# Attention with a mixture of experts: each chunk's tokens are routed and scattered inside the attention

### What does this kernel compute?

```python
x = x + _L0_conv_ref(_ln_c(x), w_qkv, w_proj, temperature)   # 8 heads of 32, 4096 tokens, softmax attention
t = _to_tokens(x)                                            # (4096, 256)
t = t + _L0_ffn_ref(_ln_t(t), router_w, w1, w2, w3)
...
def _L0_ffn_ref(x, router_w, w1, w2, w3):                    # 8 experts, hidden size 682
    flat = x.reshape(-1, C)
    probs = jax.nn.softmax(flat @ router_w.T, axis=-1)
    topk_probs, topk_idx = jax.lax.top_k(probs, 2)
    topk_probs = topk_probs / (jnp.sum(topk_probs, axis=-1, keepdims=True) + 1e-09)
    ...
    h = jax.nn.silu(h1) * h3                                 # h1, h3: flat times w1, w3 of the expert
    y = jnp.einsum('neh,ech->nec', h, w2)
    out = jnp.einsum('ne,nec->nc', gates, y)
```

### What was edited?

Each chunk's tokens are routed during a half of the attention one and a half chunks later. The logits come out of the projection's own matmuls, since the router's weights stand beside the projection's. VectorE takes over two bank copies of every half from ScalarE and runs the routing's small operations between its additions. In exchange 8 steps of a half instead of 6 are summed by DMAs, each in two pieces of 512 KB with a chain of their own. GpSimd scatters each token's row twice into a region of its expert in DRAM, so that the listing disappears and the experts' stage reads each tile by one plain DMA. The large tiles share memory across stages. The weights are loaded as soon as the last chunk's scores and values are done, and split beside and behind the routing of the last chunk.

```diff
-    AT_TAKE, AT_TOTAL, AT_DENS, AT_DEN = 1, 8, 10, 11
-    AT_INVERT, AT_TURN, AT_NORM = 12, 15, 16
-    AT_PROJ, AT_X1, AT_STAT = (18, 20, 23, 25), (22, 27), 29
-    DMA_TILES = (5, 9, 13, 17, 22, 26)
+    AT_TAKE, AT_TOTAL, AT_DENS, AT_DEN = 1, 8, 10, 13
+    AT_INVERT, AT_TURN, AT_NORM = 14, 17, 18
+    AT_PROJ, AT_X1 = (20, 23, 26, 29), (21, 24, 27, 30)
+    AT_STAT, AT_AGGR, AT_ROOT, AT_LOGIT, AT_EXP, AT_FIRST, AT_SECOND, AT_COUNT = 0, 3, 7, 10, 15, 14, 17, 20
+    AT_RANK, AT_ROW, AT_SLOT = 22, 24, 27
+    AT_AGAIN = 7
+    DMA_TILES = (3, 7, 10, 14, 17, 20, 24, 27)
+    PIECES = 2
+    PH = HALF // PIECES
...
+    def routed(hf):
+        return (hf - 3) // 2 if hf % 2 and hf >= 3 else None
...
+                sp.wait_ge(scored, 2 * STEPS)
+                sp.wait_ge(pv_done, STEPS)
+                for e in range(E):
+                    for m, w_v in ((2 * e, w1_v), (2 * e + 1, w3_v)):
+                        sp.dma_start(WX[:, m + AHEAD], w_v[:, e]).then_inc(wx_in[m], 16)
+                sp.wait_ge(totalled, HALFS)
+                sp.wait_ge(padded, 1)
+                for e in range(E):
+                    sp.dma_start(W2X[:, 2 * e + 1:2 * e + 3].rearrange("p m k c -> p (m k) c")[:, 0:HC - 1], w2[e, 0:(HC - 1) * P, :].rearrange("(k p) c -> p k c", p=P)).then_inc(w2_in[e], 16)
+                    sp.dma_start(W2X[0:HL, 2 * e + 2, HK - 1, :], w2[e, (HC - 1) * P:H, :]).then_inc(w2_in[e], 16)
...
+                def scatter(n, i):
+                    g.wait_ge(again if i else placed, n + 1)
+                    if n == 0:
+                        g.wait_ge(pads, 32)
+                    for t in range(TW):
+                        g.indirect_dma_start(xrows[:, :], bass.IndirectOffsetOnAxis(slot[:, i, t:t + 1], 0), xn[:, t], None).then_inc(scat1 if i else scat0, 16)
...
                     for k, t in enumerate(DMA_TILES):
                         i = hf * NT + t
-                        if k:
-                            g.wait_ge(dma_sum, 16 * (hf * ND + k))
-                        elif hf:
-                            g.wait_ge(whole, 16 * hf)
-                        g.wait_ge(expd, 2 * i + 2)
-                        if k:
-                            g.dma_start(flat(dsums[:]), flat(Pb[i % NP]), accum_op=ALU.add).then_inc(dma_sum, 16)
-                        else:
-                            g.dma_start(dsums[:], Pb[i % NP]).then_inc(dma_sum, 16)
+                        for a in range(PIECES):
+                            part = slice(a * PH, (a + 1) * PH)
+                            if k:
+                                g.wait_ge(dma_sum[a], 16 * (hf * ND + k))
+                            elif hf:
+                                g.wait_ge(whole, 16 * PIECES * hf)
+                            g.wait_ge(expd, 2 * i + a + 1)
+                            if k:
+                                g.dma_start(flat(dsums[:, part]), flat(Pb[i % NP][:, part]), accum_op=ALU.add).then_inc(dma_sum[a], 16)
+                            else:
+                                g.dma_start(flat(dsums[:, part]), flat(Pb[i % NP][:, part])).then_inc(dma_sum[a], 16)
+                        if k == 2 and hf >= 4 and hf % 2 == 0:
+                            scatter(hf // 2 - 2, 1)
+                    if routed(hf) is not None:
+                        scatter(routed(hf), 0)
                     if hf < LAST:
-                        g.wait_ge(dma_sum, 16 * ND * (hf + 1))
                         g.wait_ge(v_sum, VH * (hf + 1))
-                        g.dma_start(flat(sums[:, hf % 2]), flat(dsums[:]), accum_op=ALU.add).then_inc(whole, 16)
-                g.wait_ge(dma_sum, 16 * HALFS * ND)
+                        for a in range(PIECES):
+                            part = slice(a * PH, (a + 1) * PH)
+                            g.wait_ge(dma_sum[a], 16 * ND * (hf + 1))
+                            g.dma_start(flat(sums[:, hf % 2, part]), flat(dsums[:, part]), accum_op=ALU.add).then_inc(whole, 16)
+                scatter(NW - 2, 1)
+                for a in range(PIECES):
+                    g.wait_ge(dma_sum[a], 16 * HALFS * ND)
+                g.wait_ge(totalled, HALFS)
+                g.memset(W2X[:, 2::2, HK - 1, :], 0.0).then_inc(padded, 1)
+                scatter(NW - 1, 0)
+                scatter(NW - 1, 1)
...
+                def rank(n):
+                    pe.wait_ge(counted, n + 1)
+                    to = ps[:, bank(0), 0:TW * E]
+                    pe.matmul(to, before[:], both[:].rearrange("p t e -> p (t e)"), start=True, stop=False)
+                    pe.matmul(to, ones[:], cm[:].rearrange("p t e -> p (t e)"), start=False, stop=True).then_inc(last_ps, 1)
...
+                w_hi(0)
+                w_hi(1)
+                w_hi(2)
+                for t in range(TW):
+                    x1_copy(NW - 1, t)
+                s.wait_ge(x1_ready, TW * NW)
+                s.dma_start(x1_v[:, (NW - 1) * TW:, :], x1s[:, :, E:E + C]).then_inc(x1_out, 16)
+                w_hi(3)
+                spread_logits(NW - 1)
+                for m in range(4, 2 * E):
+                    w_hi(m)
+                for m in range(2 * E):
+                    w2_hi(m)
...
+                def take(hf):
+                    v.wait_ge(pv_done, (hf + 1) * NT)
+                    if hf:
+                        v.wait_ge(att_t, hf)
+                    else:
+                        v.wait_ge(dumped[2], 16)
+                    v.tensor_copy(att, ps[:, bank(hf % 2)]).then_inc(att_copied, 1)
+                def take_dens(hf):
+                    v.wait_ge(totalled, hf + 1)
+                    if hf:
+                        v.wait_ge(den_ps, hf)
+                    v.tensor_copy(dens, ps[:, bank(hf % 2)]).then_inc(dens_copied, 1)
...
+                def statistics(n, t):
+                    v.wait_ge(x1_ready, TW * n + t + 1)
+                    chain(v.bn_stats(st[:, t], x1s[:, t, E:E + C]))
+                def aggregate():
                     for t in range(TW):
-                        v.bn_stats(st[:, n * TW + t], x1s[:, t, :]).then_inc(stat, 1)
+                        chain(v.bn_aggr(mv[:, t], st[:, t]))
+                    chain(v.tensor_scalar(var[:], mv[:, :, 1], EPS_T, None, ALU.add))
...
+                def logits(n):
+                    chain(v.tensor_tensor(lg[:], x1s[:, :, 0:E], x1s[:, :, LG:LG + E], ALU.add))
+                    chain(v.tensor_tensor(lg[:], lg[:], rs[:].broadcast_to(B3), ALU.mult))
+                    chain(v.tensor_reduce(best[:, :, 0], lg[:], X, ALU.max))
+                    if n:
+                        v.wait_ge(expo, n)
+                    v.tensor_tensor(lg[:], lg[:], best[:].broadcast_to(B3), ALU.subtract).then_inc(dist, 1)
+                def one_hot(to):
+                    chain(v.tensor_reduce(top[:, :, 0], eq[:], X, ALU.max))
+                    chain(v.tensor_tensor(to, eq[:], top[:].broadcast_to(B3), ALU.is_equal))
+                def first_choice(n):
+                    v.wait_ge(dist, n + 1)
+                    chain(v.scalar_tensor_tensor(eq[:], lg[:], 0.0, rev_b, ALU.is_equal, ALU.mult))
+                    one_hot(oh[:, 0])
+                def second_choice(n):
+                    v.wait_ge(expo, n + 1)
+                    chain(v.tensor_reduce(best[:, :, 0], ex[:], X, ALU.add))
+                    chain(v.scalar_tensor_tensor(ex[:], oh[:, 0], -2.0, ex[:], ALU.mult, ALU.add))
+                    chain(v.tensor_reduce(best2[:, :, 0], ex[:], X, ALU.max))
+                    chain(v.tensor_tensor(eq[:], ex[:], best2[:].broadcast_to(B3), ALU.is_equal))
+                    chain(v.tensor_tensor(eq[:], eq[:], rev_b, ALU.mult))
+                    one_hot(oh[:, 1])
+                def count(n):
+                    chain(v.tensor_tensor(both[:], oh[:, 0], oh[:, 1], ALU.add))
+                    for t in range(TW - 1):
+                        ins = v.tensor_tensor(cm[:, t + 1], cm[:, t], both[:, t], ALU.add)
+                        if t < TW - 2:
+                            chain(ins)
+                    ins.then_inc(counted, 1)
+                def gates(n):
+                    a = slice(n * TW, (n + 1) * TW)
+                    chain(v.scalar_tensor_tensor(best[:], best[:], 1e-9, best2[:], ALU.mult, ALU.add))
+                    chain(v.tensor_scalar(best[:], best[:], 1.0, None, ALU.add))
+                    chain(v.reciprocal(best[:], best[:]))
+                    chain(v.tensor_copy(gate[:, 0, a], best[:, :, 0]))
+                    chain(v.tensor_tensor(gate[:, 1, a], best2[:, :, 0], best[:, :, 0], ALU.mult))
+                def rows(n):
+                    if n:
+                        v.wait_ge(scat1, 16 * TW * n)
+                    else:
+                        v.wait_ge(pads, 32)
+                    for t in range(TW):
+                        v.tensor_scalar(xn[:, t, 0:C], x1s[:, t, E:E + C], mv[:, t, 0:1], rs[:, t], ALU.subtract, ALU.mult).then_inc(xn_ready, 1)
+                def slots(n):
```

(158 more changed lines are left out.)

593 lines of the change are left out of this document (222 added, 371 removed).

### What does the profiler show before the change?

The page is one execution under the profiler, slowest core; times in us unless marked ns, Lnnn a source line. Parts: engine busy times, 40 slices in busy tenths (PEclk is TensorE's granted clock), DMA queues, the critical chain, the costliest instruction groups (busy, mean ns, idle before and its releaser), DMA issues. The chain is left out here.

```text
span 1873.4 us, 43703 instructions
## 1 busy us (share of the span) xinstructions
PE 1714.0 (91%) x17326; PEld 856.8 (46%) x17327; DVE 1423.2 (76%) x1547; ACT 1263.9 (67%) x1617; POOL 258.2 (14%) x313
## 2 busy tenths in 40 slices
PE   7995999999999999999999999673599999999994
PEld 3542333433333334334333343372467667766762
DVE  4765999899899998998998989648844455555456
ACT  4764999999999999999999999442322222222222
POOL 2110000011001000000000010000023322223320
PEclk9997999999999999999999999855599999999995
DMA  4563755665655656565656556394001111111118
GB/s 149 181 193 98 201 131 129 134 134 128 145 121 127 148 131 130 128 139 128 137 122 144 122 131 141 75 385 136 9 32 39 42 39 42 39 39 39 39 39 272
DMA packets 83266, 221.77 MB, mean 118 GB/s; under 512 B 11566, under 2 KB 50046, under 8 KB 68658
## 3 DMA queue, kind: packets, MB, share of 16 engines
q0 software_dynamic: 26688, 151.91, 34.7%
q1 hardware_dynamic: 56434, 67.78, 11.3%
HBM read 70.50 MB, written 25.56 MB: 51 GB/s over the span
## 5 line engine op out<-in xcount | busy, mean ns | idle before, releaser
L705 ACT ACTIVATE Pb<-ps 128x1024 f32<-128x1024 f32 x732 | 706.5, 1219 | 39.5 <-PE ps L572 37.7
L788 DVE TENSOR_TENSOR sums<-sums,Pb 128x2048 f32<-128x2048 f32 x276 | 632.5, 2292 | 48.6 <-ACT Pb L705 23.4
L572 PE MATMUL ps<-Q,K 98*32 98x512 f16 x8192 | 573.5, 382 | 24.7 <-PEq L141 18.5
L572 PEld LDWEIGHTS ps<-Q,K 98*32 98x32 f16 x8192 | 186.9, 95 | 515.2 <-issue 234.0
L588 PE MATMUL ps<-Pb,V 128*32 128x512 f32 x2928 | 379.1, 594 | 0.0
L705 ACT ACTIVATE late<-ps 128x1024 f32<-128x1024 f32 x292 | 293.6, 1218 | 9.8 <-PE ps L572 9.0
L1216 ACT ACTIVATE hT<-ps 128x512 f16<-128x512 f32 (+1 forms) x142 | 61.9, 488 | 341.6 <-PE ps L1168 341.6
L1161 PE MATMUL ps<-WX,xt 128*128 x1704 | 273.0, 309 | 11.2 <-issue 9.3
L788 DVE TENSOR_TENSOR sums<-sums,late 128x2048 f32<-128x2048 f32 x108 | 247.5, 2292 | 19.8 <-ACT late L705 9.9
L1244 DVE TENSOR_TENSOR hT<-ps,hT 128x512 f16<-128x512 f32 (+1 forms) x142 | 72.6, 553 | 192.9 <-ACT hT L1216 192.9
L1161 PEld LDWEIGHTS ps<-WX,xt 128*128 128x128 f16 x1704 | 147.4, 97 | 132.5 <-issue 31.8
(11 more groups left out here) (212 smaller groups left out, 1392.0 us busy)
## 6 DMA issues: line engine op xcount, KB each, us to landing
dsums<-Pb POOLq DMA_DIRECT2D x67, 1024.0 KB, 7.3
dsums<-late POOLq DMA_DIRECT2D x29, 1024.0 KB, 7.5
sums<-dsums POOLq DMA_DIRECT2D x15, 1024.0 KB, 7.2
wst<-in_w POOLq DMA_DIRECT2D x16, 682.0 KB, 6.1
WX<-in_w SPq DMA_DIRECT2D x16, 682.0 KB, 11.7
Y<-expert_out SPq DMA_DIRECT2D x16, 512.0 KB, 8.8
K<-kl SPq DMA_DIRECT2D x96, 64.0 KB, 2.0
Q<-q_dram SPq DMA_DIRECT2D x168, 32.0 KB, 1.8
```

Source lines behind the costliest of these rows:

```text
L572: m = pe.matmul(ps[r * D:(r + 1) * D, score_banks(h) + b], K8[0:KR, f * HALF + j, t * P + r * D:t * P + (r + 1) * D], Q8[0:KR, f, j, :], s ...
L705: s.activation(Pb[i % NP][:, 2 * a:2 * a + 2], ps[:, at:at + 2], ACT.Exp).then_inc(expd, 1)
L788: v.tensor_tensor(sums[:, hf % 2], sums[:, hf % 2], Pb[i % NP], ALU.add).then_inc(v_sum, 1)
```

### How long did it take before?

| | us |
|---|---|
| time, median of 3 (lowest, highest) | 1875.62 (1875.06, 1875.81) |
| profiled execution, its own time | 1875.47 |
| its span | 1873.4 |

### Faster or slower?

Slower: a run takes 1.2% more time than it did.

The change took 1896.53 us (median of 4, 1892.69 to 1902.04), the kernel before on the same chip 1875.36: a ratio of 1.0115, 95% interval 1.0088 to 1.0142. It is slower, 64.5 us above the forecast of 1832 and outside its range. The profiled execution took 1902.04 us, the longest of the four, with a span of 1900.3; the four scatter over 9.4 us, those of before over 0.8.

The account below looks back on a forecast made before the run. The attention was taken to be bound by TensorE, busy 1021.65 of 1050 us, and the stretch behind it by VectorE's and the loads' chain. 1875.6 - 54 (saved there) + 10 (attention's extra cost) = 1832 us, range 1816 to 1858.

Parts of the forecast that it names:

- Behind the attention: Stretch from the last half's denominators to the first gather, 153 us: first fetch near 1296 instead of 1350.4, 54 us saved.
- One small term: Behind the attention, VectorE waits for the first weight load ahead of the denominators, some 4 us.
- The step that failed: In the attention, stalls, a slightly wider projection and phase A's additions cost an estimated 10 us in all.
- The strongest rival: Attention's DMAs: nine 7.3 us transfers fill a half, each runs 5 us longer, about 1900 us; slower was given 0.06.

### Why was the prediction wrong?

**The main cause.** Each chunk of the attention is two halves, an even and an odd one, and a chunk is routed in an odd half. There VectorE has more to do than the half lasts: 66.6 us without one wait, where TensorE's rhythm is 60.4 us before the change. With some 40 small routing operations a chunk left out, VectorE needs 58.8 us there and the kernel takes 1854.13 us instead of 1896.53: 42 us. The second cause is the stores of the rows: GpSimd issues eight indirect stores a chunk in two bursts of four, 8 to 10 us each, in the queue that also issues the DMA sums. With the rows stored by SyncE to fixed places instead, the kernel takes 1879.64 us, 17 us less. With both, 1834.83 us.

**How a late VectorE stops TensorE.** VectorE's last addition of the routed half comes late, and the DMA that merges the two sums goes out 7 to 9 us ahead of its use instead of 12. It takes 6.6 to 8.1 us to land, and the next half's first DMA sum waits for it. That sum holds a buffer which ScalarE needs seven steps later, so ScalarE stops for 2.4 to 5.5 us, and TensorE behind it. With the burst in the middle of the next half comes a second such wait, of 2.9 to 7.6 us. In three of six chunks TensorE stood still at that time for another reason as well, 1.6 to 3.6 us: the chunk's input shares memory with the rows, so its load goes out only when the second burst has landed. With the rows stored by SyncE both of these went, but for waits of ScalarE of 1.4 to 2.1 us. ScalarE waited 51 us for DMAs between 300 and 1200 us, before not at all.

**Behind the attention: right in the main.** The forecast was that loads and splits of the weights start 30 us earlier, that the listing goes, and that the first fetch comes some 54 us sooner. From the last denominators to the first fetch it went from 152.8 to 90.9 us, 62 us less. The 16 splits of w2 took 34 us, against 33 foretold. One small term came out by luck: VectorE was to wait some 4 us for the first weights, and it waited 4.6 us, but for the stored rows of a chunk to land.

**The step that failed: the attention's extra cost of 10 us.** It measured 82 us: 13 up to the first total (TensorE's product that sums a half's denominators), 61 over 14 halves, 8 in the last. The step put VectorE at 123 of 131 us a chunk and the odd half overfull by some 2 us, and gave stalls, a wider projection and phase A's additions 10 us together. VectorE's added work was sized right: some 3 us more a chunk by the forecast, and 124.8 instead of 121.5 us as measured. What it was set against was not, and three things in it were off.
- A chunk lasts 126.2 us, 60.4 + 65.8, not 131. The 131 was the attention's stretch divided by eight, which holds its start and end too, and the short half is the one that gets the routing. So the odd half was overfull by 6 us, not by 2.
- An addition occupies VectorE for 2.40 us from start to start when another addition follows at once, though its row says 2.29. VectorE was thus already full in the odd half before the change, 60.3 of 60.3 us without a wait, where busy time showed 58.02, 2.3 us less. The Trainium skill (Perfetto Trace Analysis, DVE / Act Engine Instruction) says that the reported window opens when execution begins, and that the next instruction may start its reads only when this one has finished executing; the trace agrees, with 2.40 us between starts of a pair.
- The average did not help. Over a chunk VectorE needs 66.6 + 58.2 = 124.8 of 126.2 us, but the surplus of 6 us is not simply carried into the even half, since it makes the merge at the seam late. That the merge's place is what forbids it is read from the traces; no run moved the merge.

**What the prediction did not price.** GpSimd's bursts are in no term of the sum. An indirect store took 0.98 us in the experts' stage, but most of them took 2.0 us inside the attention. Their bytes were not what made them dear: with SyncE storing the same bytes the kernel was 17 us faster. What stood behind them was, in GpSimd's queue and at the load of a chunk's input, and no run tells these two apart. And the first DMA sum of the attention now stands behind constants and waits on GpSimd and goes out at 209.1 us instead of 197.8. ScalarE waits 9.1 us for it, most of the 13 us up to the first total.

**The strongest rival came near in time and was wrong in mechanism.** It gave about 1900 us, because nine transfers of 7.3 us would fill a half. They do not: the change's own first halves, which have all nine and no routing, ran at 59.7 and 65.3 us, faster than before. With six steps by DMA instead of eight these halves took the same, and the kernel as a whole was 24 us slower. The pieces of 512 KB have a median of 5.8 us to landing and go in two chains side by side.

**Left open.** Whether the same arithmetic, spread over both halves, would hide was not tried; 124.8 of 126.2 us leaves little. From the first turn of an expert's tile to the end the change takes 4.8 us longer. Of these 3.3 lie behind the issue of the last store of an expert's output, 48.3 us instead of 45.0, and every variant of the change has 48.0 to 48.4 there; why was not followed. With the two bank copies of a half put back from VectorE to ScalarE, the time stayed at 1897.98 us although VectorE's routed half got 1.2 us shorter, which the account above does not explain in full. What makes an indirect store take twice as long inside the attention was not tested either.

### What carries over to other kernels?

Budget an engine by the half, or whatever lies between two points where its work must be complete, and not by the average of a stage; take the stretch's length from two like events, and an operation's price from start to start. Where an engine shows no wait at all in a window, it is full, whatever its busy share says (58.02 of 60.31 us here). And before an in-order queue that feeds a critical chain is given more work, or a buffer is shared with a transfer, ask what stands behind it: eight short stores a chunk cost 17 us, while 9 MB instead of 7 in the DMA sums of a half cost nothing where no chunk was routed.

### What did the runs show that was not expected?

- Moving two bank copies a half from ScalarE to VectorE made the unrouted chunk faster, 125.0 instead of 126.2 us. It was the copies and not the DMA sums: with six DMA steps instead of eight it was 125.0 too, and with the copies back on ScalarE 126.3. Eight steps took the DMA share there from 0.60 to 0.80 at no cost in time.
- Taking 1.2 us a routed half off a full VectorE moved the time by nothing when ScalarE, 120 of 136 us busy a chunk, took it over.
- Most indirect stores on GpSimd took about 2.0 us beside the attention, those of the experts' stage 0.98 us.
